# Layer 0's count of edges per source: the operands of a one-hot matmul exchanged, the result transposed once

### What is the reference?

```python
edge_index = jnp.stack([src, dst])
x = _layernorm(x + _L0_gnn_ref(x, edge_index, ...))   # attention over edges
x = _layernorm(x + _L1_gnn_ref(x, edge_index, ...))   # uses deg
x = _layernorm(x + _L2_gnn_ref(x, ..., edge_index, edge_type_50))  # uses deg
x = _layernorm(x + _L3_gnn_ref(x, edge_index, edge_attr_32, ...))

# in layer 0
msg = h[src] * alpha[..., None]
out = jax.ops.segment_sum(msg, dst, num_segments=n).reshape(n, HC) + bias
# in layer 1 (row: the sources and one loop for each node)
deg = jax.ops.segment_sum(jnp.ones(row.shape, dtype=h.dtype), row, num_segments=N)
dis = deg ** (-0.5)
```

### What does the change do?

For each slot the count's matmul loads the [edges, 25] one-hot as weights and streams the [edges, 128] one; before, it was the other way round. The accumulated counts then have the 25 tiles on the partitions and 128 columns. After the loop VectorE copies them to SBUF, TensorE transposes them, and VectorE copies the result, [128, 25], to where the counts were before. That last copy stands some operations later than the copy it replaces. The numbers are the same.

```diff
-assert NT * D <= EXT_AT and DEG_AT + NT <= 8 * 512
+assert NT * D <= EXT_AT and DEG_AT + P + NT <= 8 * 512
...
-        DEGP = WIDE[:, DEG_AT:DEG_AT + NT]
+        DEGT = WIDE[0:NT, DEG_AT:DEG_AT + P]
+        DEGP = WIDE[:, DEG_AT + P:DEG_AT + P + NT]
...
-                    last = pe.matmul(DEGP, LOA0[:, g, k, :], HIA0[:, g, k, :], start=False, stop=False,
+                    last = pe.matmul(DEGT, HIA0[:, g, k, :], LOA0[:, g, k, :], start=False, stop=False,
                                      skip_group_check=True)
                 last.then_inc(ev("l0_sums"), 1)
 
             by_groups(pe, l0_sum)
 
+            pe.wait_ge(ev("counts_copied"), 1)
+            pe.transpose(DEGP, stat[0:NT, 0, :], ident[0:NT, 0:NT]).then_inc(ev("counts_turned"), 1)
             node_sums(T1, 1)
...
             v.wait_ge(ev("l0_sums"), GROUPS + LONG)
-            link(v.tensor_copy(DIS[:, 1, :], DEGP))
             link(v.tensor_copy(CNT[:, :], EXTP[:, :, 24]))
             link(v.tensor_copy(EXT[:, :, 0:8], EXTP[:, :, 0:8]))
             for part in range(1, 3):
                 link(tt(EXT[:, :, 0:8], EXT[:, :, 0:8], EXTP[:, :, 8 * part:8 * part + 8], ALU.add))
+            link(v.tensor_copy(stat[0:NT, 0, :], DEGT))
+            v.sem_inc(ev("counts_copied"), 1)
...
             made("loop_argument")
+            v.wait_ge(ev("counts_turned"), 1)
+            link(v.tensor_copy(DIS[:, 1, :], DEGP))
             v.wait_ge(ev("loop_ex"), 1)
```

### Where does the old version spend its time?

The page is one execution under the profiler, slowest core; times in us unless marked ns, Lnnn a source line. Parts: engine busy times, 40 slices in busy tenths (PEclk is TensorE's granted clock), DMA queues, the critical chain, the costliest instruction groups (busy, mean ns, idle before and its releaser), DMA issues.

```text
span 5408.8 us, 123946 instructions
## 1 busy us (share of the span) xinstructions
PE 3943.0 (73%) x24114; PEld 2967.4 (55%) x24118; DVE 3725.9 (69%) x13435; ACT 2000.5 (37%) x6684; POOL 3791.5 (70%) x3352
## 2 busy tenths in 40 slices
PE   3666199995477777774777777777772788888884
PEld 3666188885355555553555555555552455555553
DVE  6888988888555555556655555555554799999896
ACT  1333022221111111112656656665662355555553
POOL 4666877772377777772888888888883577777771
PEclk6555555555555555556988888988886899999997
DMA  5777266662333333330344444444443455555551
GB/s 128 213 215 215 63 190 194 194 194 63 108 79 79 78 78 78 78 79 24 34 36 36 36 36 35 35 35 35 36 35 75 133 141 140 140 140 140 139 140 42
DMA packets 396081, 536.73 MB, mean 99 GB/s; under 512 B 86434, under 2 KB 273900, under 8 KB 396001
## 3 DMA queue, kind: packets, MB, share of 16 engines
q0 software_dynamic: 213152, 301.19, 29.5%
q1 hardware_dynamic: 134897, 125.62, 7.8%
q10 hardware_dynamic: 47952, 109.14, 6.8%
HBM read 408.63 MB, written 127.00 MB: 99 GB/s over the span
## 4 chain that ended last, share of the span: by engine, by line
POOL 21%; DMA 20%; issue 18%; PE 17%; DVE 13%; ACTq 5%; ACT 4%; SPq 1%; DVEq 1%; POOLq 0%
POOL ACCB L475 14%; DMA acc_dram<-GR,ARENA 13%; PE WIDE L633 7%; POOL acc_dram L484 5%; DMA ARENA<-p_dram,SRCI 4%; ACTq L345 3%; PE WIDE L742 2%; DVE ARENA L1054 2%; DVE T L1054 2%; POOL ARENA L501 2%; ACT ACCB L830 2%; PE WIDE L724 2%; DVE ARENA L1610 1%; PE WIDE L788 1%; ACTq L864 1%
## 5 line engine op out<-in xcount | busy, mean ns | idle before, releaser
L484 POOL DMA_INDIRECT acc_dram<-GR,ARENA x830 | 1283.2, 1546 | 348.8 <-ACT GR L830 223.5
L467 POOL DMA_INDIRECT GR<-h_dram,SRCI x830 | 869.1, 1047 | 337.1 <-issue 237.4
L501 POOL DMA_INDIRECT ARENA<-p_dram,SRCI x830 | 819.7, 988 | 302.3 <-issue 179.8
L475 POOL DMA_INDIRECT ACCB<-h_dram,SRCI x830 | 793.3, 956 | 275.6 <-issue 252.4
L671 PE MATMUL WIDE<-ACCB 128*128 128x128 f32 x1660 | 611.2, 487 | 284.9 <-DMA ACCB<-h_dram,SRCI 217.1
L830 ACT ACTIVATE ACCB<-WIDE (+2 forms) x1667 | 641.8, 385 | 386.3 <-PE WIDE L801 328.5
L742 PE MATMUL WIDE<-ACCB 128*128 128x128 f32 x3320 | 594.8, 309 | 234.6 <-issue 234.6
L742 PEld LDWEIGHTS WIDE<-ACCB 128*128 128x128 f32 x3320 | 539.4, 220 | 389.8 <-issue 282.5
L788 PE MATMUL WIDE<-W1es,GR 128*128 128x320 f32 x1660 | 627.7, 461 | 125.8 <-DVE ARENA L1054 108.3
L1518 DVE SCALAR_TENSOR_TENSOR ACCB<-WIDE,ARENA,ACCB 128x128 f32<-128x128 f32 x1660 | 567.8, 351 | 180.3 <-ACT ACCB L962 159.9
L1058 DVE TENSOR_SCALAR ACCB<-iotab,DLC 128x128 f32<-128x128 bf16 (+1 forms) x1665 | 420.5, 287 | 303.9 <-PE WIDE L671 303.2
(11 more groups left out here) (325 smaller groups left out, 6800.7 us busy)
## 6 DMA issues: line engine op xcount, KB each, us to landing
T<-pairs_dram ACTq DMA_DIRECT2D x167, 320.0 KB
g_dram<-GR SPq DMA_DIRECT2D x166, 320.0 KB
ACCB<-g_dram ACTq DMA_DIRECT2D x166, 320.0 KB
ARENA<-src_rows_dram SPq DMA_DIRECT2D x166, 160.0 KB, 3.1
GR<-h_dram,SRCI POOLq DMA_INDIRECT x830
ACCB<-h_dram,SRCI POOLq DMA_INDIRECT x830, 2.6
acc_dram<-GR,ARENA POOLq DMA_INDIRECT x830
GR<-in_attr SPq DMA_DIRECT2D x830, 16.0 KB
```

Source lines behind the costliest of these rows:

```text
L467: pool.indirect_dma_start(GR[:, q, :], None, h_dram[:, :], row_of(j)).then_inc(landed[q], 16)
L475: pool.indirect_dma_start(GX[:, q, :], None, h_dram[:, :], row_of(j)).then_inc(l1_landed[q], 16)
L484: pool.indirect_dma_start(acc_dram[q % NACC][:, :], bass.IndirectOffsetOnAxis(ap=SCI[:, j:j + 1], axis=0), GR[:, q, :], None, compute_op=A ...
L501: pool.indirect_dma_start(HC3[:, j % RING3, :], None, p_dram[:, :], bass.IndirectOffsetOnAxis(ap=SRCI[:, j:j + 1], axis=0)).then_inc(lande ...
```

### How fast was the old version?

| what | value |
|---|---|
| median time (3 runs) | 5404.62 us (5401.33 to 5404.82) |
| profiled execution, its own time | 5410.65 us |
| its span | 5408.8 us |
| mean granted TensorE clock | 0.724 of full speed |
| busy, share of the span | PE 73%, PEld 55%, DVE 69%, ACT 37%, POOL 70% |
| the count's matmul (L638), 830 times | first at 682.4 us, last at 1271.7 us |
| the gathers of layer 0 (L467), 830 times | first at 81.2 us, last at 1253.1 us |

### Faster or slower?

| kernel | median us (lowest to highest) |
|---|---|
| before | 5404.72 (5401.33 to 5413.27) |
| exchanged | 5612.55 (5612.07 to 5616.06) |

The account below looks back on a forecast made before the run. The prediction took TensorE to bound the loop before and GpSimd's gathers after; 5 to 6 us gained at the loop's end and about 0.3 us added by the copies and turn gave -5 us: 5400 us, range 5392 to 5407.

Parts of the forecast that it names:

- TensorE sets the pace of the loop before, at 0.66 us a slot and a granted clock of 0.50: In the loop summing layer 0's messages, TensorE was taken as the limit: 830 slots from 682 to 1272 us, VectorE waiting.
- The load of 25 columns is shorter than that of 128: In each slot's count, loading 25 columns instead of 128 was to cost less than the present load of 0.15 us.
- The short load and the f32 load behind it overlap with the streams, so a slot takes 0.05 to 0.09 us less: Per slot, the 128-column stream was to cover the next load, saving 40 to 75 us of TensorE's time in all.
- The two rows of f32 loads with 4 and with 128 columns: Evidence for a cheaper short load in the count: 123 ns with 4 columns beside 224 ns with 128.
- The gathers bound the loop's end, so a faster TensorE gains 5 to 6 us: At the loop's end, sums were to finish near 1266 us instead of 1272, some 3.3 us after VectorE's last message.
- The copies and the turn add about 0.3 us: After the loop, copying the counts, transposing them and copying again was to lengthen VectorE's chain by about 0.3 us.
- The strongest way to slower, 71 us: the longer stream is paid in full: No cheaper load, nothing covered: 103 more columns, 0.086 us in each of 830 slots, giving 5476 us; chance of slower 0.05.

### Why was the prediction wrong?

The main cause of the 208 us: the count's load of 25 columns stands among loads of 128. It starts 0.16 us after the factors' matmul ahead of it, where the load of 128 started 0.01 us after it, and the f32 load behind it starts 0.21 us after the count's matmul, where it started with it. That took a slot from 0.665 to 0.96 us, 830 times. With the one-hot padded by zero columns to 128, and the operands still exchanged, the kernel took 5404.68 us where the kernel before took 5412.77; padded to 72 columns 5402.35; to 64 columns 5649.8 (one run).

- **TensorE sets the pace of the loop before, at 0.66 us a slot and a granted clock of 0.50.** Right in the main. From the first count to the last, slots of 0.665 us fill 551 of the loop's 589 us; in the other 38 TensorE waited between the groups, for ScalarE's casts and VectorE's messages where the profile names it. The prediction did not count these waits. The change added about 245 us of TensorE's work: 38 us took the place of these waits, and the loop became 207 us longer. With 64 columns loaded in the old order of operands the slot was 0.91 us and the kernel took 160 us more.
- **The load of 25 columns is shorter than that of 128.** Right, 99 ns beside 151, and without worth.
- **The short load and the f32 load behind it overlap with the streams, so a slot takes 0.05 to 0.09 us less.** This step failed. The prediction counted columns and carried over an overlap that this loop's trace showed only between loads of 128 columns. In the trace after, the short load starts 0.16 us after the factors' matmul, after a wait of 0.22 us of the weight-load side, and the f32 load starts 0.21 us after the count's matmul. The slot became 0.29 us longer. The two rows of f32 loads with 4 and with 128 columns, 123 and 224 ns, priced the load's own duration and said nothing on what happens between a narrow load and a full one.
- **The gathers bound the loop's end, so a faster TensorE gains 5 to 6 us.** The change never came to that, as its last gather started 244 us ahead of the end. The kernel padded to 128 columns did. Near the loop's end VectorE waited 3.2 to 3.7 us at a time for the gathered rows, and VectorE's last message ended 3.9 us before the copies of the sums, where the prediction had put 3.3 and the kernel before had 9.1. So the bound was sound, and it answers to a change that was not made. The gain is less plain. The loop ended when it did before, as the last gather itself came 5.1 us later in that profile; with 72 columns the last gather came 2.2 us earlier than before and the last count 7.6 us. The whole kernels gained 0.16% and 0.15%, and the profiles do not show that these come from the loop.
- **The copies and the turn add about 0.3 us.** Right: 5.10 us instead of 4.81 from the first copy to the reciprocal.
- **The strongest way to slower, 71 us: the longer stream is paid in full.** Its sign was right, its size a third of what was measured, and its mechanism wrong. With 128 columns loaded, the same 128-column stream costs nothing: 0.67 us a slot at a granted clock of 0.50, as before the change. With 64 columns loaded and only 25 streamed, as before the change, the kernel is 160 us slower.

What separates the cause from its neighbours: the cost is a step (at a granted clock of 0.50 a slot takes 0.70 us with 72 columns loaded and 0.99 with 64), it falls when the same 830 loads of 25 columns stand five in a row, with 166 waits of 0.22 us ahead of them instead of 830 (5474.83 us instead of 5612.55), and it needs neither the exchange nor the long stream (0.91 us a slot in the old order with 64 columns loaded and 25 streamed). A count that loads fewer columns also writes fewer partitions of the sums; no run separates the two. What TensorE does in these waits, and why they stand with 64 columns and not with 72, no row shows.

The clock is not the cause. It was 0.50 in the loop before and in the loop after. In the kernel with 128 columns it stood at 0.94 on average from 700 to 1250 us, while TensorE was busy for 65% of the time, but in its stretches at 0.50 the slot is already 0.67 us, against 0.96 with 25 columns at the same clock. What a narrow load costs at the full clock no run shows. What raised the clock there was not tested.

### What carries over to other kernels?

Before you narrow a stationary operand (the one that is loaded as weights), look at the columns of the loads around it: a count of 25 columns among loads of 128 cost 0.29 us a slot at a granted clock of 0.50, and zero columns that take it to 72 or 128 took the cost away. If narrow loads are needed, put them side by side: five in a row had one wait ahead of them instead of five, though that kernel was still 62 us slower than the one before the change. And price an overlap from a row with the same mixture of shapes; two durations of single loads don't tell whether they overlap. Last, multiply the slot by its count: where the product falls short of the loop, the engine waits for something there, and added work fills these waits before it lengthens the loop (here 38 of 245 us).

### What did the runs show of the hardware that was not expected?

- The step between 64 and 72 columns of a bf16 load among full ones: at a granted clock of 0.50, 0.99 us a slot with 64 columns and 0.70 with 72; the kernel with 72 took 247 us less.
- A load of 72 columns is not shorter than one of 128: the medians are 113 ns with 72 and 98 ns with 128, in two kernels whose loops ran mostly at the full clock; at 0.50 they are 184 and 151 ns. Within the narrow loads, at 0.50, 64 columns take 128 ns and 25 take 99. Why 72 take longer than 128, no run shows.
- The padded kernels leave TensorE free for a third of the loop (busy for 357 and 361 of 550 us) and gain about 0.16%: in the stretch from 700 to 1250 us it did 3160 and 3164 matmuls where the kernel before did 3100.
